# Sturm counts of a 512 x 512 tridiagonal matrix: the two directions of the recurrence on the two halves of the partitions

### What is the reference?

```python
def _L2_gnn_ref(features, A, W1, b1, W2, b2):
    deg = jnp.sum(A, axis=0) + jnp.sum(A, axis=1) - jnp.diagonal(A)
    d_inv_sqrt = jnp.where(deg > 0, jax.lax.rsqrt(deg), 0.0)
    L = jnp.diag(deg) - A
    L_norm = d_inv_sqrt[:, None] * L * d_inv_sqrt[None, :]
    _, U = jnp.linalg.eigh(L_norm)
    agg = jnp.einsum('mn,bnd->bmd', U.T, features)
    h = jax.nn.relu(agg @ W1 + b1)
    out = h @ W2 + b2
    return jnp.einsum('nm,bmd->bnd', U, out)
...
h = jnp.maximum(_layernorm(x, axis=-1), 0.0)
x = x + _L0_gnn_ref(h, adj, adj, ...)
h = jnp.maximum(_layernorm(x, axis=-1), 0.0)
x = x + _L1_gnn_ref(h, adj, ...)
h = jnp.maximum(_layernorm(x, axis=-1), 0.0)
x = x + _L2_gnn_ref(h, adj, ...)
h = jnp.maximum(_layernorm(x, axis=-1), 0.0)
x = x + _L3_gnn_ref(h, adj, ...)
```

### What was edited?

The direction from the top now has partitions 0 to 63, the one from the bottom has 64 to 127, and each partition has 56 shifts. Diagonal and squared off-diagonal are then one value per partition and row, and go in as pointer scalars. A row is two such operations for each of two halves of the lanes. `C`, `NSG` and ScalarE's `shifted` are gone. TensorE exchanges the halves of the partitions (`other`) for the joining product, and counts with a matrix that adds both halves (`both`). Groups of shifts are eight instead of four, of 64 eigenvalues each.

```diff
-LANES = 4*K
-BOTH = 2*LANES
+GROUPS = 8
+LANES = GROUPS*K
+HALVES = [slice(0, LANES//2), slice(LANES//2, LANES)]
...
-                def shifted(k0, k1, lanes):
-                    for l in lanes:
-                        i = a.activation(C[:, k0%8*SEG:(k0%8+k1-k0)*SEG, l:BOTH:LANES], DP[:, k0*SEG:k1*SEG, :],
-                                ACT.Identity, bias=NSG[:, l:l+1])
-                    i.then_inc(S['cgen'], 1)
...
-                    for q in range(2):
-                        mm = t.matmul(negs[:, 0:HALF], T['identb'][:], same[:, n%2, q*HALF:(q+1)*HALF],
-                                start=(k==0 and q==0), stop=(k==NSEG-1 and q==1))
+                    into = negs[:, 0:PART] if k<14 else negs[:, PART:2*PART]
+                    for q in range(8):
+                        mm = t.matmul(into, both[:], same[:, n%2, q*PART:(q+1)*PART], start=(k in (0, 14) and q==0),
+                                stop=(k in (13, 15) and q==7))
...
+                        if k==NSEG-1:
+                            t.wait_ge(S['pj'], it+1)
+                            t.matmul(swp, other[:], PJ[:], start=True, stop=True).then_inc(S['swp'], 1)
...
-                    v.tensor_scalar(NSG[:], SG[:], -1.0, None, ALU.mult).then_inc(S['sg'], 1)
-
-                    v.tensor_tensor(C[:, 0:2*SEG, :].rearrange("p j (c l) -> p (j c) l", c=2),
-                            flat(DP[:, 0:2*SEG, :]).unsqueeze(2).broadcast_to([P, 4*SEG, LANES]),
-                            SG[:].unsqueeze(1).broadcast_to([P, 4*SEG, LANES]), ALU.subtract).then_inc(S['first'], 1)
...
-                            v.tensor_tensor(tt[:, s%2, :], C[:, k%8*SEG+s, :], X[:, s+1, :], ALU.mult).then_inc(S['term'], 1)
-                            nt += 1
+                            for f, w in enumerate(HALVES):
+                                if s:
+                                    v.wait_ge(minor[f], n*SEG+s)
+                                v.scalar_tensor_tensor(out=tt[:, s%2, w], in0=SG[:, w], scalar=D2[:, j:j+1],
+                                        in1=X[:, s+1, w], op0=ALU.subtract, op1=ALU.mult).then_inc(term[f], 1)
...
-                            if s+1<SEG:
-                                cross(s+1, j+1)
-                            v.wait_ge(S['term'], nt)
-                            p = v.tensor_tensor(X[:, s+2, :], tt[:, s%2, :], mm_[:, s%2, :], ALU.add)
-                            p.then_inc(S['minor'], 1)
+                            for f, w in enumerate(HALVES):
+                                v.wait_ge(term[f], n*SEG+s+1)
+                                v.scalar_tensor_tensor(out=X[:, s+2, w], in0=X[:, s, w], scalar=E2[:, j:j+1],
+                                        in1=tt[:, s%2, w], op0=ALU.mult, op1=ALU.add).then_inc(minor[f], 1)
...
+                            v.tensor_tensor(PJ[:], X[:, SEG:SEG+2, :], SC[:].unsqueeze(1).broadcast_to([P, 2, LANES]),
+                                    ALU.mult).then_inc(S['pj'], 1)
+                            v.wait_ge(S['pj'], it+1)
+                            v.wait_ge(S['swp'], it+1)
+                            L(v.tensor_tensor(jn[:, 0:2, :], PJ[:], swp, ALU.mult))
```

More of the change, by code:

```diff
@@ L130, in setup @@
         rows = T['YT'][:, 0:3, :]
-        iK = sb('iK', [P, 4, 7], mybir.dt.int32)
-        iJ = sb('iJ', [P, 4], mybir.dt.int32)
-        iG = sb('iG', [P, 28], mybir.dt.int32)
+        iK = sb('iK', [P, 8, 7], mybir.dt.int32)
+        iJ = sb('iJ', [P, 8], mybir.dt.int32)
+        iG = sb('iG', [P, 56], mybir.dt.int32)
         iR = sb('iR', [P, 512], mybir.dt.int32)
@@ L197, in _ @@
                 e.memset(T['half'][:], -0.5)
-                e.iota(iK[:], pattern=[[0, 4], [1, 7]], base=1, channel_multiplier=0)
-                e.iota(iG[:], pattern=[[1, 28]], base=1, channel_multiplier=28)
+                e.iota(iK[:], pattern=[[0, 8], [1, 7]], base=1, channel_multiplier=0)
+                e.iota(iG[:], pattern=[[1, 56]], base=1, channel_multiplier=56)
                 e.iota(iR[:], pattern=[[1, 512]], base=0, channel_multiplier=0)
-                e.iota(iJ[:], pattern=[[128, 4]], base=0, channel_multiplier=1).then_inc(g0, 1)
+                e.iota(iJ[:], pattern=[[64, 8]], base=0, channel_multiplier=1).then_inc(g0, 1)
                 e.wait_ge(g0, 1)
@@ L1075 @@
 SMALLEST = 2.0**-100
-def lanes2(ap, n):
-    return ap.rearrange("p (c l) -> p c l", c=2) if n is None else ap.unsqueeze(2).broadcast_to([P, 2, n])
 SEGMENTS = NPASS*NSEG
@@ L1141, in eigvals @@
         sb = lambda n, s, d=F32: ctx.enter_context(nc.sbuf_tensor('ew_'+n, s, d))
-        lo = sb('lo', [P, 4])
+        lo = sb('lo', [P, GROUPS])
         h = sb('h', [P, 1])
@@ L1147, in eigvals @@
         YT, whhT = T['YT'], T['whhT']
[L1148 to L1158, removed]
+        D2 = YT[:, 0, 0:256]
+        E2 = YT[:, 0, 256:512]
+        PR = sb('PR', [P, 3, SEG+2, LANES])
+        tt = YT[:, 1, 0:2*LANES].rearrange("p (a b) -> p a b", a=2)
+        MG = YT[:, 3, 0:2*LANES].bitcast(I32)
+        MX = sb('MX', [P, LANES])
+        SC = sb('SC', [P, LANES])
+        PJ = sb('PJ', [P, 2, LANES])
         jn = sb('jn', [P, 3, LANES])
-        sgn = flat(whhT[:, 0:2, :])[:, 0:(SEG+2)*BOTH].bitcast(BF16).rearrange("p (a b) -> p a b", a=2)
-        same = flat(whhT[:, 2:4, :])[:, 0:SEG*BOTH].bitcast(BF16).rearrange("p (a b) -> p a b", a=2)
+        sgn = flat(whhT[:, 0:2, :])[:, 0:(SEG+2)*LANES].bitcast(BF16).rearrange("p (a b) -> p a b", a=2)
+        same = flat(whhT[:, 2:4, :])[:, 0:SEG*LANES].bitcast(BF16).rearrange("p (a b) -> p a b", a=2)
         cnt = sb('cnt', [P, LANES])
[L1163 to L1166, removed]
+        cnth = sb('cnth', [P, LANES//2])
+        cmp_ = sb('cmp', [P, GROUPS, K])
+        m = sb('m', [P, GROUPS])
+        lam8 = sb('lam8', [P, GROUPS])
+        H = sb('H', [P, 2, 640])
+        absE = sb('absE', [P, 512])
+        g1 = sb('g1', [P, 512])
+        g2 = sb('g2', [P, 512])
+        other = sb('other', [P, P])
+        both = sb('both', [P, P], BF16)
         x, U, V, ag = T['x'], T['U'], T['V'], T['ag']
@@ L1185, in eigvals @@
         pairs = ctx.enter_context(nc.psum_tensor('ew_pairs', [P, 4, 512], F32))
-        mps = negs[:, 480:484]
-        S = {n:PS('ew_'+n) for n in 'ch term minor scale sg first cgen dp seg sgn pair same cntd cnt H m mread half lnvar lnrs ln0 hn unit taken st mv var rs ln1'.split()}
-        HALF = SEG*BOTH//2
+        mps = negs[:, 480:480+GROUPS+1]
+        swp = negs[:, 256:256+2*LANES].rearrange('p (a b) -> p a b', a=2)
+        S = {n:PS('ew_'+n) for n in 'ch pj swp termA termB minorA minorB carry scale seg sgn pair same cntd cnt H m mread half lnvar lnrs ln0 hn unit taken st mv var rs ln1'.split()}
+        HALF = SEG*LANES//2
+        PART = HALF//4
+        term, minor = [S['termA'], S['termB']], [S['minorA'], S['minorB']]
         norms = [(p, i) for parts in plan for p, i in parts if p in ('n0', 'n1')]
@@ L1246, in take @@
                             evacuate(part, i, q)
-                a.wait_ge(S['dp'], 1)
                 for it in range(NPASS):
@@ L1251, in _ @@
                         late = steps(it*NSEG-1)
[L1252 to L1259, removed]
+                        take(late)
+                        late = []
                     for k in range(NSEG):
@@ L1269, in _ @@
                             equal(n-1)
-                        if k==0:
-                            shifted(4, 8, range(7))
                         if k==NSEG-1:
@@ L1276, in _ @@
                             take(now[:2])
[L1277 to L1280, removed]
                         if k<NSEG-1:
@@ L1358, in _ @@
                             into = pairs[:, 2*(n%2)+q, 0:HALF]
-                            t.matmul(into, T['identb'][:], sgn[:, n%2, 2*BOTH+q*HALF:2*BOTH+(q+1)*HALF], start=True,
+                            t.matmul(into, T['identb'][:], sgn[:, n%2, 2*LANES+q*HALF:2*LANES+(q+1)*HALF], start=True,
                                     stop=False)
-                            mm = t.matmul(into, T['identb'][:], sgn[:, n%2, BOTH+q*HALF:BOTH+(q+1)*HALF], start=False,
+                            mm = t.matmul(into, T['identb'][:], sgn[:, n%2, LANES+q*HALF:LANES+(q+1)*HALF], start=False,
                                     stop=True)
@@ L1381, in _ @@
                         t.wait_ge(S['H'], 1)
-                        for g in range(4):
+                        for g in range(GROUPS+1):
                             for k in range(2):
-                                mm = t.matmul(mps[:, g:g+1], H[:, k, g*P:(g+1)*P], T['ones'][:, 0:1], start=k==0,
-                                        stop=k==1)
+                                mm = t.matmul(mps[:, g:g+1], H[:, k, g*64:g*64+P], T['ones'][:, 0:1], start=k==0, stop=k==1)
                         mm.then_inc(S['m'], 1)
@@ L1394, in _ @@
                 v.tensor_scalar(lnr[:], lnv[:], 1.0/P, 1e-5, ALU.mult, ALU.add).then_inc(S['lnvar'], 1)
-                v.tensor_copy(DP[:, :, 0:1], D[:, 0:256].unsqueeze(2))
```

(112 more changed lines are left out.)

### What did one profiled run look like?

The page is one execution under the profiler, slowest core; times in us unless marked ns, Lnnn a source line. Parts: engine busy times, 40 slices in busy tenths (PEclk is TensorE's granted clock), DMA queues, the critical chain, the costliest instruction groups (busy, mean ns, idle before and its releaser), DMA issues. The chain is left out here.

```text
span 5339.4 us, 83156 instructions
## 1 busy us (share of the span) xinstructions
PE 3559.5 (67%) x23918; PEld 2776.3 (52%) x23918; DVE 3710.0 (69%) x23964; ACT 1717.0 (32%) x6827; POOL 95.9 (2%) x184
## 2 busy tenths in 40 slices
PE   5666666666666666655556778876801878877778
PEld 5666665555556665555553444443500555555555
DVE  7888887888887777777777889889998222222222
ACT  2223322222222222222224455655600232233333
POOL 0000000000000000000000000000000000000000
PEclk6555555555555555555557889988955887778888
DMA  2000000000000000000000000000000000000000
GB/s 83 2 2 2 2 2 1 1 1 1 1 1 1 1 1 1 1 1 1 1 1 1 1 1 1 1 1 1 1 1 16 0 4 4 4 4 4 4 4 4
DMA packets 15162, 21.96 MB, mean 4 GB/s; under 512 B 621, under 2 KB 10394, under 8 KB 14234
## 3 DMA queue, kind: packets, MB, share of 16 engines
q1 hardware_dynamic: 14746, 17.20, 1.1%
HBM read 10.90 MB, written 6.29 MB: 3 GB/s over the span
## 5 line engine op out<-in xcount | busy, mean ns | idle before, releaser
L1037 PE MATMUL hh_redc<-hh_rc,g_ones 128*128 128x2 f32 x1020 | 299.2, 363 | 613.5 <-DVE hh_rc L780 613.5
L1037 PEld LDWEIGHTS hh_redc<-hh_rc,g_ones 128*128 128x128 f32 x1020 | 255.3, 311 | 669.3 <-DVE hh_rc L780 669.3
L1000 PEld LDWEIGHTS hh_yps<-hh_XR,g_ag 128*128 128x128 bf16 x11469 | 582.2, 121 | 2.0 <-DVE g_ag L895 2.0
L542 PE MATMUL p_ps<-p_hs,g_wihT 128*128 128x128 f32 (+3 forms) x1152 | 382.2, 445 | 140.2 <-DVE p_hh L427 81.4
L1000 PE MATMUL hh_yps<-hh_XR,g_ag 128*128 128x3 bf16 x11469 | 458.4, 167 | 1.9 <-DVE g_ag L895 1.9
L996 PE MATMUL hh_redb<-hh_red,g_ones 128*128 128x2 f32 x1022 | 284.6, 348 | 225.3 <-ACT hh_sqa L943 224.6
L954 ACT ACTIVATE g_G<-hh_gn,hh_sn 128x1 f32<-128x1 f32 x510 | 150.1, 294 | 812.3 <-DVE hh_gn L729 812.3
L996 PEld LDWEIGHTS hh_redb<-hh_red,g_ones 128*128 128x128 f32 x1022 | 255.5, 310 | 266.4 <-DVE hh_red L694 213.0
L1039 PE MATMUL hh_upd<-hh_ry,g_ones 128*128 128x1 f32 x1020 | 299.0, 362 | 140.2 <-DVE hh_ry L792 139.2
L542 PEld LDWEIGHTS p_ps<-p_hs,g_wihT 128*128 128x128 f32 x1152 | 243.4, 240 | 204.1 <-DVE p_hh L427 95.9
L1039 PEld LDWEIGHTS hh_upd<-hh_ry,g_ones 128*128 128x128 f32 x1020 | 255.4, 311 | 162.1 <-DVE hh_ry L792 162.1
(11 more groups left out here) (464 smaller groups left out, 8784.4 us busy)
## 6 DMA issues: line engine op xcount, KB each, us to landing
out_dram<-p_ob SPq DMA_DIRECT2D x16, 256.0 KB, 2.4
g_V<-in_adj_dram SPq DMA_DIRECT2D x1, 1024.0 KB, 5.5
lstm_weights<-g_wihT SPq DMA_DIRECT2D x1, 1024.0 KB, 4.0
lstm_weights<-g_whhT SPq DMA_DIRECT2D x1, 1024.0 KB, 6.0
g_wihT<-lstm_weights SPq DMA_DIRECT2D x1, 1024.0 KB, 4.8
g_whhT<-lstm_weights SPq DMA_DIRECT2D x1, 1024.0 KB, 6.9
g_w<-in_L_gnn_W_dram SPq DMA_DIRECT2D x1, 512.0 KB
su_w<-in_L_gnn_W_dram SPq DMA_DIRECT2D x2, 128.0 KB
```

Of the source, the lines that this page charges most:

```text
L542: i = t_.matmul(dst, T['wihT'][:, q, gate*P:(gate+1)*P], w[:, ab, :], start=True, stop=t==0)
L1000: mm = t.matmul(yps[:, 3*mb:3*mb+3], Ab[:, k, nb, mb*P:(mb+1)*P], XH[:, nb, 1::2], start=(nb==kb and k==0), stop=(nb==3 and k==2))
L1037: t.matmul(redc[:, 2*j:2*j+2], ones[:], rc[:], start=True, stop=True).then_inc(S['redc'], 1)
```

### How long did it take before?

| | |
|---|---|
| median of three runs | 5336.69 us (5335.39 to 5338.33) |
| the profiled execution | 5341.14 us, span 5339.4 us |
| PE busy | 3559.5 us (67%) |
| DVE busy | 3710.0 us (69%) |
| ACT busy | 1717.0 us (32%) |

### Did it help?

Change in run time: +2.7%.

The changed kernel takes 5477.93 us, median of four runs (5476.97 to 5482.04), against 5336.97 us before: a ratio of 1.0266, 95% interval 1.0248 to 1.0283, 141 us slower. The profiled execution spans 5476.8 us.

What follows compares the result with a forecast made beforehand. VectorE's recurrence was taken as the bound, becoming bound by issue. Rows 192, segment ends 8 and exchange 5, less 46 for the shifted diagonal, were summed to +159 us; it predicted 5492 us, range 5425 to 5540.

Steps and rivals of the forecast that it cites:

- VectorE's recurrence bounds the stretch, and the next stage waits for its eigenvalues: Where the change acts, VectorE's recurrence is the bound; TensorE and ScalarE follow it, and ScalarE's freed time is off the path.
- A small operation with a pointer takes 248 ns, and the next independent one starts 0.08 us before its end, so 0.168 us apart: In the new recurrence, 28-element pointer operations were spaced by about 0.248 - 0.08 = 0.168 us, four taking 0.67 us.
- a row of 0.66 us: Length taken for a recurrence row of four pointer operations: 0.15 us more than before in each of 1280 rows.
- the 0.64 that it named for a fixed part that overlaps a little more: Recurrence row of 0.64 us if the fixed part overlaps a little more with short operations.
- This term, forecast at 192 us: Added time of the recurrence's rows: 0.15 us more in each of 1280 rows, 192 us.
- The total, 5492 us: Whole changed kernel: 192 + 8 + 5 - 46 = +159 us, predicted as 5492 us; slower by over 0.2% had chance 0.93.
- The halves overlap well and hide the dependence: In a row, the dependence chain of two times 0.28 us hides beneath four operations' 0.67 us; VectorE becomes bound by issue.
- The shifted diagonal is worth 46 us: Removing ScalarE's shifted diagonal saves its 34.6 us delay and 10.1 us of subtractions, about 46 us with small negations.
- Segment ends 0.1 us longer, 1 us a pass for the exchange: Rescaling perhaps 0.1 us longer in 80 segments (8 us); exchanging halves through TensorE perhaps 1 us in each of five passes.
- The other side, 5225 us if the pointer were fetched ahead: 28-element operations finish in about 0.19 us, rows take 0.45 us, kernel about 5225 us; faster by over 0.2% had chance 0.05.

### Why was the prediction right?

The main cause of the 141 us is the pointer scalar: each of the four operations of a row, on 28 elements, takes 242 ns and holds VectorE for 0.159 us, so a row lasts 0.634 us where three operations on 56 elements lasted 0.507. With constants in place of the pointers and nothing else changed the kernel took 5233.1 us, and with the pointers kept but the same constants behind them 5479.6 us: 246.5 us for the pointers alone. Without that price the new layout is 108 us faster than the kernel before (5340.7 us on that chip).

Point by point:

- *VectorE's recurrence bounds the stretch, and the next stage waits for its eigenvalues.* Right. The eigenvalues come 139.5 us later and everything behind them takes as long as before, within 2 us. ScalarE's 153 us less of busy time bought only the end of VectorE's waits for it.
- *A small operation with a pointer takes 248 ns, and the next independent one starts 0.08 us before its end, so 0.168 us apart.* Right in kind, 5% too high: 242 ns and 0.159 us. The 0.08 us came from a pair of 512-element operations 0.67 us apart. At 1.04 ns an element (a plain operation on 1792 elements took 2018 ns, one on 56 took 216) 512 elements are 0.53 us, so 0.14 us of that spacing is fixed; for 28 elements, 0.03 us, 0.13 us is. The prediction took a row of 0.66 us, and it is 0.634; the 0.64 that it named for a fixed part that overlaps a little more was closer. This term, forecast at 192 us, measured 1280 x 0.127 = 163 us.
- *The total, 5492 us.* It came within 14 us of the 5478 us in part by luck. The term of the rows was 29 us too high, a wait of 5 us was left out, the diagonal was worth 3 us less and the segment ends cost 1 us more than taken; and the prediction's own terms, +159 us, add up to 5496 us and not to 5492.
- *The halves overlap well and hide the dependence.* They do overlap and the dependence is hidden, but it buys nothing here, and the prediction did not ask what it costs. With each operation over all 56 lanes, hence half of the operations, the kernel took 5436.5 us, 41 us less. The chain of two dependent operations, 0.625 us a row, is as short as the four occupied slots, and its holes take up the rescaling operations: a segment's end adds 0.56 us instead of 0.93. With constants the halves do pay: 5281.7 us whole, 5233.1 us in halves. The row of the kernel before, 0.507 us, is about as long as such a chain of two without pointers (0.50 us on 56 elements with constants); its third operation ran in the hole.
- *The shifted diagonal is worth 46 us.* Right. With it left out of four of the five passes in the kernel before, the time fell by 34 us, where four fifths of 46 are 37; five fourths of 34 are 43.
- *Segment ends 0.1 us longer, 1 us a pass for the exchange.* The first was given without a working and came out: 0.11 us, or 9 us in 80 segments. From the rescaled product to the last operation of the join a pass took 0.84 us and takes 1.82, of which 0.93 is the wait for TensorE: 5 us in five passes. Left out was a wait of 7.2 us, 2.1 before, for TensorE's sum of the histogram in the first pass. Nine groups of it are summed now instead of four, 36 matmul records instead of 16, and they take 7.06 us instead of 1.95: the granted clock was 1.00 (2.4 GHz) in this stretch before, and is 0.65 and then 0.50 (1.2 GHz) now, after TensorE had waited 3.1 us for the histogram instead of 2.05. At the rate of the kernel before 36 records would take 4.4 us, an estimate, so about half of the added wait is the clock.
- *The other side, 5225 us if the pointer were fetched ahead.* It did not happen: the operation takes 242 ns and not 190. The run with constants, where it takes 185 ns, shows that the number was sound: 5233.1 us with a row of 0.44 us.

The terms as measured: 163 for the rows, 9 for the segment ends, 5 for the exchange, 5 for the histogram, less 43 for the diagonal, 139 us, against 139.5 us at the eigenvalues. Counted from the first write of the shifts it is 142.0 us, since in the profiled run of the changed kernel these came 2.5 us earlier (2846.4 and 2848.9); no run shows where the last 3 us lie.

The Trainium skill (Vector Engine (DVE) Microarchitecture Reference, Measured stream behaviour on trn2) has built-in operations at 1.0417 ns a column and about 75 ns for each instruction once they overlap. The plain operations of the kernel before agree: 56 elements make 58 + 75 = 133 ns by it, an estimate, and independent ones start 0.13 us apart. So do the ones with constants: 28 elements make 104 ns, and the second half starts about 0.105 us after the first (0.29 us for the pair, 0.185 for one). The pointer operations do not: on the same 28 elements 159 ns are measured, so there the measurement decides.

### What carries over to other kernels?

For operations on a few dozen elements the form of the scalar matters more than the size: before fusing two tensor operations into one that takes a scalar by pointer, price the pointer (0.05 us of engine time and 0.06 us of latency here) against the operation that is saved. Splitting a dependent chain into interleaved halves pays only while the engine has holes. Once the fixed prices of the halves fill it, undo the split, because the holes also carry the odd work for nothing (here 41 us). Where a table of per-row values can't be a constant, three plain operations a row can beat two pointer ones (here 0.507 against 0.625 us a row on the same 56 elements).

### What did the runs show of the hardware?

A pointer scalar lengthens a short operation by a nearly fixed amount: 242 against 185 ns on 28 elements, 277 against 216 ns on 56. The spacing of independent ones, beyond 1.04 ns for each element, is about the same at both sizes seen with it: 0.13 us at 28 elements and 0.14 us at 512, where 56-element operations without it show 0.07 us (0.13 us apart, less 0.058).

Unexpected was that a scalar operation with a constant is no dearer than a plain two-tensor one: 216 ns on 56 elements for both. The second arithmetic step of the fused operation thus cost nothing here as long as its scalar did not come by pointer. What in the pointer's path takes the time, and why it is not hidden under the operation in front, no run here shows.
